# Two message-passing layers on a graph: first sums, node stage and second route in one sequence of steps, and one copy of the first route on ScalarE instead of GpSimd

**Profile.** The page is one execution under the profiler, slowest core; times in us unless marked ns, Lnnn a source line. Parts: engine busy times, 40 slices in busy tenths (PEclk is TensorE's granted clock), DMA queues, the critical chain, the costliest instruction groups (busy, mean ns, idle before and its releaser), DMA issues.

```text
span 1805.5 us, 35530 instructions
## 1 busy us (share of the span) xinstructions
PE 1261.3 (70%) x12865; PEld 878.7 (49%) x12904; DVE 1196.6 (66%) x1487; ACT 680.4 (38%) x1308; POOL 1080.8 (60%) x1064
## 2 busy tenths in 40 slices
PE   5377777877777638888887755555553767777786
PEld 3123222322222237787777344454443656666654
DVE  9999889999889547777645211111113899888845
ACT  0567667667666601111123322232231222222221
POOL 4468888888888800000011177777775898888832
PEclk9588778878888768999965556555566898888865
DMA  8356666666666596666601477777765555655501
GB/s 269 85 169 204 186 185 193 197 189 201 185 186 191 185 305 189 208 208 202 195 27 31 123 215 215 213 210 214 211 186 186 202 190 186 211 186 204 176 1 38
DMA packets 229850, 323.05 MB, mean 179 GB/s; under 512 B 103434, under 2 KB 185488, under 8 KB 229670
## 3 DMA queue, kind: packets, MB, share of 16 engines
q1 hardware_dynamic: 200438, 234.61, 44.1%
q0 software_dynamic: 29232, 86.09, 13.2%
HBM read 185.07 MB, written 135.52 MB: 178 GB/s over the span
## 4 chain that ended last, share of the span: by engine, by line
PE 35%; DVE 19%; POOL 15%; issue 14%; DMA 9%; ACT 5%; SPq 2%; DVEq 0%; ACTq 0%; POOLq 0%
PE psum L2249 9%; DMA rec<-row1s,dest 8%; DVE M L1610 8%; POOL rec L1887 7%; PE psum L2211 6%; POOL hbuf L1899 4%; PE psum L2222 3%; POOL hbuf L1908 3%; PE psum L2368 3%; PE psum L2343 2%; PE psum L2257 2%; DVE hot L1668 2%; DVE H L2451 1%; PE psum L2407 1%; ACT rec_row L2072 1%
## 5 line engine op out<-in xcount | busy, mean ns | idle before, releaser
L1870 POOL DMA_INDIRECT rec<-rec_row,dest x261 | 349.3, 1338 | 78.9 <-issue 47.7
L2211 PE MATMUL psum<-M,abuf 128*128 128x512 bf16 x745 | 256.0, 460 | 117.0 <-DVE M L1610 111.5
L1887 POOL DMA_INDIRECT rec<-row1s,dest x261 | 262.0, 1004 | 121.8 <-ACT row1s L2150 62.7
L2328 PE MATMUL psum<-qwin,U 128*128 128x64 bf16 x3132 | 183.3, 235 | 151.1 <-ACT row1s L2150 124.6
L2328 PEld LDWEIGHTS psum<-qwin,U 128*128 128x128 bf16 x3132 | 163.8, 125 | 172.0 <-ACT row1s L2150 114.7
L1750 DVE TENSOR_SCALAR U<-dst,part 32x2048 bf16<-32x2048 bf16 x66 | 50.7, 768 | 286.4 <-DMA dst<-routed 281.1
L1610 DVE TENSOR_TENSOR M<-slot_no,place 128x3072 bf16<-128x3072 f16 x131 | 232.3, 1773 | 2.0
L2249 PE MATMUL psum<-rbuf,hot 128*128 128x192 bf16 x1960 | 184.7, 256 | 67.0 <-DVE hot L1668 38.4
L2072 ACT ACTIVATE rec_row<-psum 128x776 bf16<-128x776 f32 x261 | 212.4, 816 | 13.9 <-PE psum L2222 13.9
L2066 ACT ACTIVATE U<-psum 128x512 bf16<-128x512 f32 x261 | 156.4, 599 | 159.7 <-PE psum L2211 149.8
L1882 POOL TENSOR_TENSOR rstd<-var,power 128x7 f32<-128x7 f32 x7 | 13.0, 1860 | 336.2 <-DVE var L1700 336.2
(11 more groups left out here) (230 smaller groups left out, 1928.1 us busy)
## 6 DMA issues: line engine op xcount, KB each, us to landing
rbuf<-rec SPq DMA_DIRECT2D x49, 970.0 KB, 5.1
keyb<-keyT SPq DMA_DIRECT2D x49, 640.0 KB, 5.5
r1buf<-rec SPq DMA_DIRECT2D x49, 640.0 KB, 4.4
routed<-U SPq DMA_DIRECT2D x65, 396.0 KB
U<-routed SPq DMA_DIRECT2D x65, 384.0 KB
stage<-in_edge_attr SPq DMA_DIRECT2D x65, 192.0 KB, 4.3
rec<-zero_rec SPq DMA_DIRECT2D x1, 9312.0 KB, 31.2
dst_b<-routed SPq DMA_DIRECT2D x65, 128.0 KB, 2.6
```

The costliest lines, as they stand in the source:

```text
L1870: pool.indirect_dma_start(out=rec0, out_offset=bass.IndirectOffsetOnAxis(ap=dest[:, j:j + 1], axis=0), in_=rec[j % RB][:, :], in_offset=No ...
L1887: pool.indirect_dma_start(out=rec1, out_offset=bass.IndirectOffsetOnAxis(ap=dest[:, j:j + 1], axis=0), in_=row1[j % RB][:, :], in_offset=N ...
L2211: ins = pe.matmul(psum[:, i % 2, :], abuf[s][:, i % QG, k, :], M[i // 2 % 3][:, i % 2 * KE + k, :], start=(k == 0), stop=(k == KE - 1))
L2328: ins = pe.matmul(psum[:, 6 + j % 2, c * D:(c + 1) * D], U1[sg % 4][:, q, c * P:(c + 1) * P], qwin[sg % 4][:, q, a, :], start=(a == 0), st ...
```

**Old kernel.**

- time, median of 3 runs: 1803.13 us (1786.94 to 1820.23)
- profiled execution: 1807.12 us, span 1805.5 us
- TensorE (PE) busy: 1261.3 us, 70%
- VectorE (DVE) busy: 1196.6 us, 66%
- GpSimd (POOL) busy: 1080.8 us, 60%
- ScalarE (ACT) busy: 680.4 us, 38%
- DMA: 323.05 MB, mean 179 GB/s
- granted TensorE clock, mean: 0.759

**Reference program.**

```python
def _L0_gnn_ref(edge_index, edge_type, entity_emb, relation_emb, att_w, att_b, W_w, W_b):
    head = entity_emb[edge_index[0]]
    tail = entity_emb[edge_index[1]]
    rel = relation_emb[edge_type]
    att_scores = jax.nn.sigmoid(jnp.concatenate([head, rel], axis=-1) @ att_w + att_b)
    aggr_emb = jax.ops.segment_sum(att_scores * tail, edge_index[0], num_segments=6250)
    return jnp.tanh(aggr_emb @ W_w.T + W_b)

def _L1_gnn_ref(x, edge_index, edge_attr, ew1, eb1, ew2, eb2, nw1, nb1, nw2, nb2):
    row, col = edge_index
    edge_features = jnp.concatenate([x[row], x[col], edge_attr], axis=-1)
    messages = jax.nn.relu(edge_features @ ew1 + eb1) @ ew2 + eb2
    aggregated = jax.ops.segment_sum(messages, row, num_segments=x.shape[0])
    out = jax.nn.relu(jnp.concatenate([x, aggregated], axis=-1) @ nw1 + nb1)
    return out @ nw2 + nb2

# x (6250, 64) f32; src, dst (100000,) int32, sorted by dst; edge_attr_32 (100000, 32) f32; edge_type_2 in {0, 1}
edge_index = jnp.stack([src, dst])
x = _layernorm(x + _L0_gnn_ref(edge_index, edge_type_2, x, ...))
x = _layernorm(x + _L1_gnn_ref(x, edge_index, edge_attr_32, ...))
```

**Change tried.** The three stages become one sequence of 63 steps (`STEPS`). Step s sums bucket s, while s < 49; the node stage of chunk k is cut into phases of one step each, from step 7(k+1) on; supergroups of the second route start at step 14 (`LEAD`), those whose windows lie in the q of chunk k (`SG_BOUND`) in steps 14 + 7k to 20 + 7k. So q's table may be read while later chunks are not yet stored; a fifth flag sends inputs whose windows run ahead of that to the general path. PSUM banks are given out anew: sums in banks 0 and 1, second route in 2 and 3, node stage in 4 to 7. `keyp` and `q_out` become small rotating buffers, and the tiles `dst_b` and `dst1` go: the row lands in U and is compared in place. In the first route ScalarE instead of GpSimd copies the attributes' second parts into `abuf`, under a semaphore of its own (`rest_in`).

```diff
+NODES_CHUNK = C7 * P
+PER_GROUP = N * GR / E
+AHEAD_NODES = 96
+LEAD = 14
+SG_BOUND = [0] + [int((NODES_CHUNK * (c + 1) - AHEAD_NODES) / PER_GROUP) // QG for c in range(NC - 1)] + [NSG]
+STEPS = C7 * (NC - 1) + LEAD + C7
+KEYS_STEP = HI + C7 - 1
+assert KEYS_STEP + NC < STEPS
+SG_AT = [[] for _ in range(STEPS + 1)]
+for c in range(NC):
+    for sg in range(SG_BOUND[c], SG_BOUND[c + 1]):
+        SG_AT[C7 * c + LEAD + (sg - SG_BOUND[c]) * C7 // (SG_BOUND[c + 1] - SG_BOUND[c])].append(sg)
+GROUPS_AT = [[j for sg in sgs for j in range(sg * QG, min(sg * QG + QG, NG))] for sgs in SG_AT]
+
+
+def chunk_of(sg):
+
+    return max(c for c in range(NC) if SG_BOUND[c] <= sg)
+
+
+def in_stage(s, phase):
+
+    k, r = divmod(s - C7 - phase, C7)
+    return k if r == 0 and 0 <= k < NC else None
...
+            def node_one_hot(sg):
                 dve.wait_ge(dst1_in[sg % 2], 16 * (sg // 2 + 1))
                 real = min(QG, NG - sg * QG)
-                dve.tensor_scalar(U1[sg % 4][3 * A:P, 0:real, :], dst1[sg % 2][3 * A:P, 0:real, :], part_32[3 * A:P, 0:1], None, ALU.is_equal).then_inc(b1_ready, 1)
+                dve.tensor_scalar(U1[sg % 4][3 * A:P, 0:real, :], U1[sg % 4][3 * A:P, 0:real, :], part_32[3 * A:P, 0:1], None, ALU.is_equal).then_inc(b1_ready, 1)
+
+            for s in range(STEPS):
+                if s + 1 < HI:
+                    hot_pairs(s + 1)
+                if 0 <= s - 1 < HI:
+                    sums_of(s - 1)
+                for sg in SG_AT[s + 1]:
+                    node_one_hot(sg)
+                for phase, work in ((1, normalize), (2, scale_rows), (4, rest_of), (5, last_of)):
+                    if in_stage(s, phase) is not None:
+                        work(in_stage(s, phase))
...
                     pool.wait_ge(at_done, 4 * sg - 8)
                 pool.tensor_copy(abuf[sg % 3][:, :, :, 0:A], stage_u[sg % 3].rearrange("p q (k c) -> p q k c", k=KE))
-                pool.tensor_copy(abuf[sg % 3][:, :, :, 3 * A:AR], e_cols[:, sg * QG:(sg + 1) * QG, :, :])
-
-            def copy_rest(sg):
-                pool.wait_ge(attr_rest, sg + 1)
-                pool.tensor_copy(abuf[sg % 3][:, :, :, A:2 * A], rest_u[sg % 2].rearrange("p q (k c) -> p q k c", k=KE)).then_inc(keys_in, 1)
...
+            def power_of(k):
                 pool.wait_ge(n_step, at["var", k])
                 if k >= 2:
                     pool.wait_ge(n_x1, k - 1)
                 pool.tensor_tensor(rstd[k % 2][:, :], var[k % 2][:, :], power[:, :], ALU.pow).then_inc(n_rstd, 1)
 
-            pool.wait_ge(zeroed1, 32)
-            for j in range(NG):
-                pool.wait_ge(row1_ready, j + 1)
-                pool.indirect_dma_start(out=rec1, out_offset=bass.IndirectOffsetOnAxis(ap=dest[:, j:j + 1], axis=0),
-                                        in_=row1[j % RB][:, :], in_offset=None).then_inc(scattered[j % RB], 16)
+            for s in range(STEPS):
+                for i, j in enumerate(GROUPS_AT[s]):
+                    pool.wait_ge(row1_ready, j + 1)
+                    pool.indirect_dma_start(out=rec1, out_offset=bass.IndirectOffsetOnAxis(ap=dest[:, j:j + 1], axis=0),
+                                            in_=row1[j % RB][:, :], in_offset=None).then_inc(scattered[j % RB], 16)
+                    if i == 1 and in_stage(s, 2) is not None:
+                        power_of(in_stage(s, 2))
+                if not GROUPS_AT[s] and in_stage(s, 2) is not None:
+                    power_of(in_stage(s, 2))
...
+            def load_routes(sg):
                 real = min(QG, NG - sg * QG)
                 if sg >= 4:
                     sp.wait_ge(t1_done, 4 * sg - 12)
-                sp.dma_start(U1[sg % 4][0:3 * A, 0:real, :], routed[sg, 0:3 * A, 0:real, :]).then_inc(routes_in[sg % 4], 16)
                 if sg >= 2:
                     sp.wait_ge(b1_ready, sg - 1)
-                sp.dma_start(dst1[sg % 2][3 * A:P, 0:real, :], routed[sg, AR - 1:AR, 0:real, :].to_broadcast([NW, real, SC])).then_inc(dst1_in[sg % 2], 16)
+                sp.dma_start(U1[sg % 4][3 * A:P, 0:real, :], routed[sg, AR - 1:AR, 0:real, :].to_broadcast([NW, real, SC])).then_inc(dst1_in[sg % 2], 16)
+                sp.dma_start(U1[sg % 4][0:3 * A, 0:real, :], routed[sg, 0:3 * A, 0:real, :]).then_inc(routes_in[sg % 4], 16)
+                sp.wait_ge(q_stored, 16 * (chunk_of(sg) + 1))
                 load_q_windows(sg)
+
+            def store_q(k):
+                sp.wait_ge(n_split, 2 * k + 2)
+                sp.dma_start(q_parts[k * C7 * P:(k + 1) * C7 * P].rearrange("(h p) a d -> p h a d", p=P), q_out[k % 2][:, :, :, :]).then_inc(q_stored, 16)
+
+            load_bucket(0)
...
+            for s in range(STEPS):
+                if s + 2 < HI:
+                    load_bucket(s + 2)
+                if s == 2:
+                    zero_tails(rec1, zero_rec[:, :].bitcast(f32), S * D, zeroed1)
+                if in_stage(s, 6) is not None:
+                    store_q(in_stage(s, 6))
+                if s == KEYS_STEP + 1:
+                    sp.wait_ge(k_copied, 2)
+                    sp.dma_start(keyT[0:8 * P, :].rearrange("(n p) c -> p n c", p=P), key_rows[:, 0:8, :]).then_inc(k_stored, 16)
+                    sp.dma_start(keyT[8 * P:TILES * S, :], key_rows[0:TILES * S - 8 * P, 8, :]).then_inc(k_stored, 16)
+                for sg in SG_AT[s + 1]:
+                    load_routes(sg)
 
             for s in range(RB):
                 sp.wait_ge(scattered[s], 2 * n_scattered[s])
+            sp.wait_ge(k_stored, 32)
...
+            def copy_rest(sg):
+                act.wait_ge(attr_rest, sg + 1)
+                if sg >= 3:
+                    act.wait_ge(at_done, 4 * sg - 8)
+                act.activation(abuf[sg % 3][:, :, :, A:2 * A], rest_u[sg % 2].rearrange("p q (k c) -> p q k c", k=KE), ACT.Copy).then_inc(rest_in, 1)
+
+            copy_rest(0)
...
+                if q == 2 and sg + 1 < NSG:
+                    copy_rest(sg + 1)
...
+            def weigh(b):
                 act.wait_ge(v_done, b + 1)
...
+            for s in range(STEPS):
+                if 0 <= s - 1 < HI:
+                    weigh(s - 1)
+                for i, j in enumerate(GROUPS_AT[s]):
+                    if i == 2:
+                        node_work(s)
+                    act.wait_ge(t1_done, j + 1)
+                    if j >= RB:
+                        act.wait_ge(scattered[j % RB], n_scattered[j % RB] + 16 * (j // RB))
+                    act.activation(row1[j % RB][:, :], psum[:, 2 + j % 2, 0:S * D], ACT.Copy).then_inc(row1_ready, 1)
+                if len(GROUPS_AT[s]) <= 2:
+                    node_work(s)
+                if s + 2 < HI:
+                    pair_bucket(s + 2)
 
 
...
+            def sum_tile(b, r, t):
+
+                if r == 0 and t == 0:
+                    pe.wait_ge(r_in[b % 3], 16 * (b // 3 + 1))
+                    pe.wait_ge(hot0_ready, b + 1)
+                    if b >= 2:
+                        pe.wait_ge(weighed_ready, 2 * (b - 1))
+                for c in range(S):
+                    ins = pe.matmul(psum[:, b % 2, r * 3 * D:(r + 1) * 3 * D], hot0[b % 2][:, 2 * (t * S + c) + r, :], slot_parts(rbuf[b % 3], t, c),
+                                    start=(t == 0 and c == 0), stop=(b == HI - 1 and t == TB - 1 and c == S - 1))
...
+            pe.wait_ge(late_set, 2)
+            for s in range(STEPS):
+                groups, parts = GROUPS_AT[s], 2 * (TB + 1)
+                for i in range(parts):
+                    if s < HI and i % (TB + 1) < TB:
+                        sum_tile(s, i // (TB + 1), i % (TB + 1))
+                    elif s < HI - 1:
+                        sum_remainder(s, i // (TB + 1))
+                    for j in groups[i * len(groups) // parts:(i + 1) * len(groups) // parts]:
+                        route_nodes(j)
+                    if i == parts // 2 - 1:
+                        node_work(s)
+                        if s == KEYS_STEP:
+                            transpose_keys()
+                        if KEYS_STEP < s <= KEYS_STEP + NC:
+                            linear_x1(s - KEYS_STEP - 1)
+
+            pe.wait_ge(x_linc, NC)
```

More of the change, by code:

```diff
@@ L1314, in bass_gnn_two_layers @@
         keyc = sb("keyc", [P, TILES, S, 2], bf16)
+        nT = [sb(f"nT{s}", [W, C7 * P]) for s in range(2)]
+        th = [sb(f"th{s}", [P, C7, D]) for s in range(2)]
+        tmp = sb("tmp", [P, C7, D])
         sums = ExitStack()
-        keyp = sb("keyp", [P, TILES, 2 * S, 2], bf16, sums)
+        keyp = [sb(f"keyp{s}", [P, TB, 2 * S, 2], bf16, sums) for s in range(3)]
+        keypr = [sb(f"keypr{s}", [P, 1, 2 * S, 2], bf16, sums) for s in range(2)]
         wide = sb("wide", [P, 2, D], to=sums)
@@ L1322, in bass_gnn_two_layers @@
         weighed = [sb(f"weighed{s}", [P, 2, 3 * D], to=sums) for s in range(2)]
-        sums.close()
[L1324 to L1338, removed]
+        q_out = [sb(f"q_out{s}", [P, C7, 3, D], bf16, sums) for s in range(2)]
```

(116 more changed lines are left out.)

299 lines of the change are left out of this document (111 added, 188 removed).

**Estimate beforehand.** TensorE, DMA and GpSimd, all near full and coupled by in-order queues, were to bound the shared steps. Merged stages at 531 instead of 714 us save 183, the first route 8: 1803 - 191 gives 1612 us, range 1550 to 1685.

**Outcome.** The edit saved 9.7% of the run time.

The changed kernel takes 1622.26 us (median of 10 runs, 1617.99 to 1632.68) against 1802.9 us (10 runs), a ratio of 0.9026 with a 95% interval of 0.8993 to 0.9059: 181 us less. The forecast was 1612 us, range 1550 to 1685.

A forecast was written before the change was run, and what follows sets the result against it.

The forecast's parts named there:

- Shared steps: Steps 14 to 48, each one bucket of sums with 5.1 second-route groups: 9.7 us a step, 340 us in all.
- three loads of 8.1 to 8.4 us: Per shared step: TensorE 8.1 us, DMA 8.1 us at 300 GB/s, GpSimd's groups about 8.4 us.
- the 15%: In shared steps, allowance for three nearly full resources coupled by in-order queues: 9.7 us taken, against 8.4 us for GpSimd.
- The price of a quiet group: Second route alone: scatter 1.00 us beside an idle VectorE, with 0.3 us between scatters.
- The price of a scatter beside a busy VectorE: GpSimd's scatter in shared steps: 1.34 us, against 1.00 us beside an idle VectorE.
- Steps 0 to 13: First 14 steps, holding sums alone: 5.1 us a bucket, 71 us in all.
- The node stage's seams: The node stage's chain, spread over steps, costs perhaps 15 us at the seams.
- The last 14 steps: End of the sequence, second route: 81 groups at 1.29 us, 105 us.
- The sum for the whole stretch: Sums, node stage and second route together: 531 us instead of 714 us, 183 us less.
- The copy on ScalarE: First route: GpSimd loses a copy of 0.70 us per four groups, VectorE about as full; 8 us counted.

**Why the prediction was right, and where its terms were off.**

**The main cause.** The kernel is faster because the second route's 261 scatters, which GpSimd issues one after another, now start while the sums still run, in which GpSimd had nothing to do; and the node stage fills no gap of its own. With the second route held back until all 49 buckets were summed, and all else as changed, the kernel took 1732.33 us, 110 us more than the 1622.26 of the changed kernel (104 by the ratios to the kernel before). The other 73 us of that comparison (1805.06 to 1732.33) are there without sharing. The gap from the last matmul of the sums to the first scatter of the second route was 113.5 us before the change and 4.3 us in that kernel, but its sums, with the node stage among them, took 60 us more and its route 5 us more: 45 us are left of it. Another 13 us are the shorter way from the first route to the sums, and 15 us a first route that ended earlier in that one execution.

**What sets the pace of the second route: GpSimd.** Between the end of one scatter and the start of the next lie at least about 0.30 us, which the page doesn't count as busy. From the first scatter to the last, 432.4 us, the scatters took 334.0 us, 261 gaps of 0.30 us took 78, six small operations of the node stage on GpSimd took 9.5, and 11 us are left in which GpSimd waited for another engine. Taking work off the others didn't shorten this: with the routed attribute rows of three groups in four not loaded from the fifth supergroup on, 15% fewer bytes in the shared steps, it was 432.5 us, and with 8 instead of 12 matmuls a group 437.9. Adding to GpSimd did lengthen it: a memset ahead of each shared scatter, worth 34 us by the timeline, made it 456.8 us and the kernel 17 us slower (13 by the ratios). With the route's loads put ahead of the bucket's, TensorE's wait for windows of q fell from 36 to 10 us, but its wait for ScalarE's copies rose from 10 to 51; the scatters took 442.6 us and the kernel 1635.56. No run took work off GpSimd in these steps, so what it would give is not shown.

**Shared steps, forecast at 9.7 us, measured at 9.1.** The forecast took three loads of 8.1 to 8.4 us (TensorE, DMA, GpSimd), GpSimd's the largest, and added about 15% because queues that work in order don't reach the largest of them. For the shared and the last steps together that is 445 us, and they took 432.4. GpSimd's load alone, as the forecast priced it, is 399 us; the missing 33 are 13 us of longer scatters, 9.5 us of the node stage's operations on GpSimd and 11 us of waits. So the coupling that the 15% stood for, 46 us, was worth 11, and the rest was work of GpSimd that the forecast had priced too low or left out. That the two errors nearly cancel is luck. The price of a quiet group (0.99 us and the gap, forecast from the kernel before) held: 1.01 us and the gap in the last steps.

**The price of a scatter beside a busy VectorE nearly held.** The forecast took 1.34 us from the first route instead of the second route's 1.00; measured was 1.41 us in the shared steps. The timeline of the changed kernel shows how it arises (start in us, length in us, engine and line, operation; in brackets the idle time before it):

```profile
849.63 0.96 POOL L1911 DMA_INDIRECT rec<-row1s,dest  x1 [0.30 <-issue]
...
850.70 2.83 DVE L1674 TENSOR_TENSOR hot<-iota_key,keyp 128x5120 bf16<-128x5120 bf16 x1 [0.68 <-ACT keyp L2126]
...
850.89 3.46 POOL L1911 DMA_INDIRECT rec<-row1s,dest  x1 [0.30 <-issue]
...
853.53 0.81 DVE L1681 TENSOR_REDUCE acc<-weighed 128x64 f32<-128x384 f32 x1
...
854.66 0.96 POOL L1911 DMA_INDIRECT rec<-row1s,dest  x1 [0.30 <-issue]
```

Most scatters take 0.96 us, and the one that starts while VectorE's one-hot of 2.83 us runs ends 0.82 us after it, after 3.46 us; the three other buckets between 850 and 890 us have one of 2.72, 2.56 and 3.07 us each. All 34 scatters of the shared steps that take over 2 us are of this kind, each the first to start during a one-hot, and each ends 0.82 to 0.85 us after it. One that is already running when the one-hot starts is hardly held: at 871.01 us one took 1.01 us with a one-hot from 871.23. The Trainium skill, "SBUF — State Buffer", section "SBUF: two separate sides", says that of a VectorE operation with two inputs in SBUF and a GpSimd operation that reads SBUF the one that starts first holds the other up for the whole instruction. The trace agrees for the scatters, as the one-hot has two such inputs and the scatter reads its row numbers there; the one-hots are no longer for them, 2.826 us in the mean against 2.817 in the sums before the change, beside an idle GpSimd.

**Steps 0 to 13, forecast at 71 us, took 115.5.** This is the term that was most mis-sized. The forecast took the sums' pace from the middle of their old stage, 5.1 us a bucket. Three costs stand in the first steps and not in that row. The zero fill of `rec1`, 6 MB, keeps the buckets' loads waiting: from 660 to 680 us the DMA share is 1.05 and TensorE works 3.8 us, and ScalarE's longest wait for a bucket in these steps is 21.3 us. With the fill issued ahead of the first route those steps took 96.4 us, 19 us less; the kernel as a whole was not faster (1620.85 us), as the first route's first scatter came 19 us later. And TensorE stands still for 10.7 us after the first bucket, as its timeline there shows, while VectorE computes the attention's inputs. Before the change that chain ran ahead of the first matmul, which started 25.5 us after the first route's last scatter; now it starts 12.8 us after it. So 12.7 of the 44 us missed here are won back ahead of these steps. The third cost is the node stage's first chunk and the hand-over to the second route. TensorE's waits from 616 to 741 us have one for the last bucket's sums ahead of the chunk and one for the first windows of q:

```profile
PE psum L2337 <- DMA qwin<-q_parts: 4.5, 1, 4.5
...
PE psum L2346 <- DVE acc L1681: 4.1, 1, 4.1
```

With some 6 us of the chunk's own matmuls on TensorE that is about 15 us, what is left of the 44 after fill and attention.

**The node stage's seams, forecast at 15 us, cost more where nothing hid them.** Some 15 us stand in steps 0 to 13 alone, and with the route held back the sums took 60 us more than before the change, of which fill and attention explain about 30: by that estimate six chunks of the node stage cost the other 30. In the steps shared with the route GpSimd sets the pace, and what the node stage adds to that is its 9.5 us on GpSimd and a part of the waits.

**The last 14 steps, forecast at 105 us, took 114.4,** as GpSimd had about 86 scatters left when they began and not 81, at 1.31 us each. The sum for the whole stretch was 531 us and it took 547.9; the earlier start of the sums made up for 12.7 of the difference.

**The copy on ScalarE, forecast at 8 us, gave nothing that can be measured.** With the copy back on GpSimd the kernel took 1624.93 us, a ratio to the kernel before of 0.9012 (0.8975 to 0.905) against 0.9026. GpSimd and VectorE are both nearly full in the first route (86% and 87% busy from 400 to 620 us before the change), so relieving one of them may move little; the forecast said so and still counted 8 us. Of the 18.5 us by which the first route's last scatter came earlier in the two profiled executions, the copy may explain about 7: the last scatter starts at 622.7 us with the copy back on GpSimd and at 612.7 to 619.0 us, 615.7 in the mean, in six executions with it on ScalarE. The rest is one execution of the kernel before against these, and is left open.

**What to carry to other kernels.**

When stages in a row are limited by different engines, price the merged stage by the engine with the largest load per step. Take each operation from a row with the same neighbours as it will have (a scatter beside a busy VectorE, not beside an idle one), count the gap that the engine leaves between two operations though the page calls it idle, and add what other stages will bring onto that engine. Here that comes, at the measured prices, to 421 of 432 us for GpSimd. Price the first steps by themselves: bulk transfers and set-up chains that were hidden in an idle start stand in the open once the stage starts earlier. A busy share of 80 to 90% on several engines doesn't say which of them sets the pace: subtract the fixed gaps and see which one still waits. And measure in the timeline what an added operation really adds, before its cost is read as proof that an engine has time to spare.

**What the runs showed of the hardware.**

A saving on TensorE was undone by its granted clock: with 8 instead of 12 matmuls a group in the second route, 3210 matmuls in 315 us were busy 255.8 us at a mean granted clock of 0.86, where 3957 were busy 258.3 us at 0.94. The sums' matmuls, the same in both, took 0.117 instead of 0.107 us each. Runs with all 12 matmuls had means of 0.87 to 0.94 in that stretch, so a part of the fall may be no more than their spread. These means lie between the two levels of 1.2 and 2.4 GHz. The Trainium skill, "TensorE: Matmul & The Clock Gate", Part 1, describes a clock that is switched between half and full rate by how busy TensorE has lately been. The windows agree: with the second route by itself, held back behind the sums, the mean was 0.55 with TensorE busy 54% of the time, and in the shared steps it was 0.94 with 82%.

An engine's busy share can hide that it is full. Between two scatters that follow each other GpSimd left 0.30 us in which it did nothing else: 87 scatters in the last steps took 88.1 us with 26.4 us of idle time between them. A memset of 0.33 us put between them lengthened the pair by only 0.19 us, from 1.26 to 1.45 us.
